# Decoding four-bit weights by chained parametric relus in halves of 768 columns, with the attention interleaved by feature block, in a post-norm transformer layer

### What does this kernel compute?

```python
# x: 8 x 256 x 512, 32 heads of 16 features; everything float32
def attention(x):
    q, k, v = (heads(x @ W.T + b) for W, b in ((Wq, bq), (Wk, bk), (Wv, bv)))
    scores = where(causal, q @ k.T / sqrt(16), -inf)
    return merge(softmax(scores) @ v) @ Wo.T + bo

def ffn(x):                      # hidden size 1792
    Wg, Wu, Wd = (NF4_CODE[q] * absmax_of_its_block_of_64 for q in (gate_q, up_q, down_q))
    return (silu(x @ Wg.T) * (x @ Wu.T)) @ Wd.T

x = layernorm(x + attention(x))
x = layernorm(x + ffn(x))
```

### What does the change do?

The decode becomes two chains of parametric relus on ACT: chain A of four and chain B of one, both from the codes, so five activations for each unit. DVE clamps A, joins B (with a floor) to it, and multiplies by the scales; POOL has no part in the decode. The codes land in the weight slot itself and are decoded in place, with one side buffer; every tile has its own slot, so nothing waits for `down` to free one. The scales arrive repeated from the host. The attention goes by four blocks of features: place, scores by query, maxima, with the projections and values between; the maxima go from SBUF to the query stack without DRAM; the value products write 32 rows each, and the sums come from a tile of ones. Normalising the heads is one operation over 128 rows. All matmuls that only keep TensorE busy around the first norm are gone. Norm, transposes and the first gate and up go by token half; the last three `down` steps come at the end.

```diff
-BEHIND = 2
-LEAD = 7
-WARM_START, WARM_NORM = 32, (48, 10, 16)
+WARM_START, WARM_NORM = 32, (0, 0, 0)
-ACT_STEPS = [('stage', 2, 0), ('line',), ('stage', 3, 0), ('stage', 2, 1), ('stage', 3, 1)]
-DVE_STEPS = [('join', 0), ('stage', 1, 0), ('join', 1), ('stage', 2, 2), ('join', 3)]
-POOL_STEPS = [("join", 2), ("scale",)]
+CHAIN_A = [(-0.08982729820991721, 1.0121376330134149, -1.3021566944951153),
+           (-1.0, 0.71081108749868, 0.8506528643671762),
+           (-1.0, 0.17567521174601866, 1.0422158664592946),
+           (-1.0, -0.2548280579262117, 2.272574725108702)]
+CLAMP = (-1.346251128626364, 0.2712260928805088)
+CHAIN_B = [(-0.30380719900131203, 2.402582146257253, 0.5885362050594898)]
+FLOOR, OFFSET = -0.5979924528446104, 0.05633101763088923
+HALVED = MT
+UNITS = [(tile, n * TILE // 2, TILE // 2) for tile in range(HALVED) for n in range(2)]
+UNITS += [(tile, 0, TILE) for tile in range(HALVED, MT)]
+HELD = 3
+HIDDEN = HELD + 2
+    BENDS = [("a", 0), ("b", 0), ("a", 1), ("a", 2), ("a", 3)]
+    def act_steps(self):
+        return [(u, *bend) for u in range(len(UNITS)) for bend in self.BENDS]
+    def dve_steps(self):
+        return [(u, step) for u in range(len(UNITS)) for step in ("clamp", "join", "scale")]
+    def bend(self, act, u, chain, n):
+        first = n == 0
+        scale, bias, slope = (CHAIN_A if chain == "a" else CHAIN_B)[n]
+        to = self.aside(u) if chain == "a" else self.place(u)
+        if first:
+            act.wait_ge(self.codes_loaded[u], 16)
+            if chain == "a" and u >= SIDES:
+                act.wait_ge(self.joined, u - SIDES + 1)
+            if chain == "b":
+                act.wait_ge(self.bent, self.bends(u, "a", 0))
+            of = self.place(u).bitcast(I32)
         else:
+            act.wait_ge(self.bent, self.bends(u, chain, n - 1))
+            of = to
+        self.nc.scalar.activation(to, of, ACT.Prelu, bias=bias, scale=scale, alpha=slope).then_inc(self.bent, 1)
+    def dve_step(self, dve, u, step):
+        to, aside = self.place(u), self.aside(u)
+        if step == "clamp":
+            dve.wait_ge(self.bent, self.bends(u, "a", len(CHAIN_A) - 1))
+            self.nc.vector.tensor_scalar(aside, aside, *CLAMP, ALU.max, ALU.min).then_inc(self.clamped, 1)
+        elif step == "join":
+            dve.wait_ge(self.clamped, u + 1)
+            self.nc.vector.scalar_tensor_tensor(to, to, FLOOR, aside, ALU.max, ALU.add).then_inc(self.joined, 1)
         else:
+            dve.wait_ge(self.joined, u + 1)
+            dve.wait_ge(self.scales_loaded[u % LOADED], 16 * (u // LOADED + 1))
+            self.nc.vector.scalar_tensor_tensor(to, to, OFFSET, self.scales[:, u % LOADED, 0:UNITS[u][2]], ALU.subtract,
+                                           ALU.mult, reverse0=True).then_inc(self.scaled, 1)
...
 FILLS = {
+    'act': [1, 1, 2, 2, 0, 1, 2, 2, 7, 1, 1, 0, 6, 0, 12, 0, 4, 1, 2, 0, 0, 0, 0, 0, 2, 0, 2, 0, 2, 0, 2, 0, 2, 0,
+         2, 0, 13, 4, 0, 4, 8, 8, 8, 7, 8, 8, 8, 7, 0, 0, 0, 0, 0],
+    'dve': [0, 0, 0, 2, 0, 0, 1, 2, 0, 0, 0, 0, 0, 1, 1, 1, 1, 0, 0, 0, 0, 0, 2, 0, 3, 0, 0, 0, 0, 0, 1, 1, 3, 0, 0,
+         0, 0, 0, 8, 3, 3, 0, 2, 1, 5, 4, 6, 4, 5, 5, 4, 5, 4, 6, 0, 0, 0, 0],
 }
...
+            def move_maxima(f):
+                act.wait_ge(rows_done, f + 1)
+                nc.scalar.activation(max_rows[:, f], ps_x[f % 2][0:ROWS, 0:P], ACT.Copy,
+                                     scale=-1.0).then_inc(rows_copied, 1)
...
+                for e in range(2):
+                    row = stack_q[64 * e + 3 * HD:64 * e + 3 * HD + 1, GROUP * f:GROUP * (f + 1)]
+                    act.dma_start(row.rearrange("p g (t n) -> p (g t) n", t=QT).bitcast(F32),
+                                  max_rows[ROWS // 2 * e:ROWS // 2 * (e + 1), f].bitcast(F32)).then_inc(max_loaded[f], 16)
...
+            def place_features(f):
+                if f:
+                    pe.wait_ge(reduced, GROUP * f)
...
+            def weigh(k):
+                f, a = divmod(k, 2)
+                pe.wait_ge(exp_done, 2 * k + 2)
...
+                for kind in range(2):
                     for keys in range(2):
+                        for i in range(2):
+                            for e in range(2):
+                                quarter = 2 * i + e
+                                rows = slice(32 * quarter, 32 * quarter + 32)
+                                left = ones[:, a] if kind else v[:, keys, f, quarter, a]
+                                done = nc.tensor.matmul(ps_o[f % 2][rows, L * kind + P * keys:L * (kind + 1)], left,
+                                                        pt[:, 2 * k % 4 + i, e, L * keys:L + P * keys],
+                                                        start=a == 0 and kind == 0 and keys == 0,
+                                                        stop=a == 1 and kind == 1 and keys == 1, skip_group_check=True)
...
+            for n in range(4):
+                project(n)
+            place_features(0)
+            project(4)
+            project(5)
+            for g in range(GROUP):
+                scores_by_query(g)
+            place_features(1)
...
+            scores_by_key(0)
+            scores_by_key(1)
+            turn_maxima(3)
+            for k in range(PAIRS // 2):
+                if k + 1 < PAIRS // 2:
+                    scores_by_key(2 * k + 2)
+                    scores_by_key(2 * k + 3)
+                weigh(k)
...
+            for t in range(QT):
+                turn_tokens(t)
+                pe.wait_ge(xt_copied, t + 1)
+                gate_up(0, slice(t * P, (t + 1) * P), t == QT - 1)
+            for j in range(1, MT):
                 gate_up(j)
+                if j <= MT - HELD:
+                    pe.wait_ge(hid_done, j)
+                    down(j - 1, 0)
+                    down(j - 1, 1).then_inc(down_done, 1)
             for t in range(QT):
+                for j in range(MT - HELD, MT):
+                    if t == 0:
+                        pe.wait_ge(hid_done, j + 1)
+                    done = down(j, t)
+                done.then_inc(added, 1)
```

More of the change, by code:

```diff
@@ L23 @@
 MT = M // P
-TASKS = H // 4
 PAIRS = H // 2
-HALF = PAIRS // 2
+GROUP = PAIRS // KT
 CAUSAL = P + L
-BEHIND = 2
-LEAD = 7
-OGROUP = 4
-VW = P + HD
-WARM_START, WARM_NORM = 32, (48, 10, 16)
+ROWS = 2 * GROUP * QT
+WARM_START, WARM_NORM = 32, (0, 0, 0)
 MASKED = -1.0e30
 EPS = 1e-5
[L40 to L46, removed]
@@ new lines, with table, bend, last_unit @@
+UNITS += [(tile, 0, TILE) for tile in range(HALVED, MT)]
+SIDES = 3
+LOADED = 3
+HELD = 3
+HIDDEN = HELD + 2
+def table(identity=False):
+    def bend(x, scale, bias, slope):
+        z = scale * x + bias
+        return np.where(z < 0, (1.0 if identity else slope) * z, z)
+    a = b = np.arange(16.0)
+    for layer in CHAIN_A:
+        a = bend(a, *layer)
+    for layer in CHAIN_B:
+        b = bend(b, *layer)
+    return OFFSET - np.clip(a, *CLAMP) - np.maximum(b, FLOOR)
+def last_unit(tile, columns):
+    return max(u for u, (of, start, _) in enumerate(UNITS) if of == tile and start < columns)
@@ new lines, with __init__, bends, place @@
+class Dequantiser:
+    def __init__(self, nc, sb, sem, slots, codes_in, scales_in):
+        self.nc, self.slots, self.codes_in, self.scales_in = nc, slots, codes_in, scales_in
+        self.scales = sb("scales", [P, LOADED, TILE], F32)
+        self.side = sb("side", [P, SIDES, TILE], F32)
+        self.codes_loaded = [sem(f"codes_loaded{u}") for u in range(len(UNITS))]
+        self.scales_loaded = [sem(f"scales_loaded{i}") for i in range(LOADED)]
+        self.bent, self.clamped, self.joined, self.scaled = sem("bent"), sem("clamped"), sem("joined"), sem("scaled")
+    BENDS = [("a", 0), ("b", 0), ("a", 1), ("a", 2), ("a", 3)]
[3 more added lines that the diff above has]
+        return [(u, step) for u in range(len(UNITS)) for step in ("clamp", "join", "scale")]
+    def bends(self, u, chain, n):
+        return len(self.BENDS) * u + self.BENDS.index((chain, n)) + 1
+    def place(self, u):
+        tile, start, width = UNITS[u]
+        return self.slots(tile)[:, start:start + width]
+    def aside(self, u):
+        return self.side[:, u % SIDES, 0:UNITS[u][2]]
+    def load_codes(self, sp, u):
+        tile, start, width = UNITS[u]
+        sp.dma_start(self.place(u).bitcast(I32), self.codes_in[tile, :, start:start + width]).then_inc(
+            self.codes_loaded[u], 16)
+    def load_scales(self, sp, u):
+        tile, start, width = UNITS[u]
@@ L123, in load_scales @@
         if u >= LOADED:
             sp.wait_ge(self.scaled, u - LOADED + 1)
[L126 to L136, removed]
@@ L153, in wait_slot @@
[L153 to L169, removed]
-        else:
[L171 to L198, removed]
-        else:
-            piece = self.piece[:, u % BUFFERS, i - 1]
-            self.wait_staged(dve, u, i, len(chain) - 1 - BOUNDED[i])
-            self.wait_joined(dve, u, JOINS["dve"][JOINS["dve"].index(i) - 1])
```

(170 more changed lines are left out.)

473 lines of the change are left out of this document (158 added, 315 removed).

### What does the profiler show before the change?

The page is one execution under the profiler, slowest core; times in us unless marked ns, Lnnn a source line. Parts: engine busy times, 40 slices in busy tenths (PEclk is TensorE's granted clock), DMA queues, the critical chain, the costliest instruction groups (busy, mean ns, idle before and its releaser), DMA issues.

```text
span 251.8 us, 2863 instructions; the slowest of 8 cores (248.8 to 251.8 us)
## 1 busy us (share of the span) xinstructions
PE 200.3 (80%) x876; PEld 138.5 (55%) x876; DVE 233.8 (93%) x262; ACT 147.6 (59%) x201; POOL 134.1 (53%) x88
## 2 busy tenths in 40 slices
PE   7399988487877979869599998979497879629690
PEld 6289944244466757734597765655364556315440
DVE  8956899899999999999999999999999999999635
ACT  2078798621675988786557776565466767642000
POOL 8905157505259826525826656666565565666001
PEclk9979999755589999988978888888868888875776
DMA  5999838563334542333343554554554444410002
GB/s 123 284 228 285 218 89 239 143 161 95 79 81 100 109 92 71 106 75 91 92 124 68 93 129 92 117 125 125 125 122 110 99 93 128 87 56 0 0 0 83
DMA packets 11407, 28.57 MB, mean 113 GB/s; under 512 B 1792, under 2 KB 2944, under 8 KB 11008
## 3 DMA queue, kind: packets, MB, share of 16 engines
q1 hardware_dynamic: 11168, 28.32, 45.6%
q10 hardware_dynamic: 224, 0.07, 0.1%
HBM read 27.82 MB, written 0.56 MB: 113 GB/s over the span
## 4 chain that ended last, share of the span: by engine, by line
DVE 60%; issue 18%; DMA 8%; PE 4%; SPq 4%; POOL 3%; ACTq 1%; ACT 1%; DVEq 1%; POOLq 0%
DVE sum L204 31%; DVE piece L190 17%; DMA codes<-q_codes 8%; DVE inverses L574 3%; DVE red L641 2%; PE ps_o L829 2%; DVE hid L667 2%; POOL sum L216 1%; PE ps_s L683 1%; SPq L127 1%; ACTq L519 1%; DVE stack_k L608 1%; DVE maxima L648 1%; DVE at_t L578 1%; ACT piece L176 1%
## 5 line engine op out<-in xcount | busy, mean ns | idle before, releaser
L216 POOL TENSOR_TENSOR sum<-sum,piece 128x768 f32<-128x768 f32 x27 | 59.3, 2198 | 97.3 <-DVE sum L204 97.3
L176 ACT ACTIVATE piece<-codes,fold_at 128x768 f32<-128x768 int32 x56 | 52.0, 929 | 54.3 <-POOL sum L216 47.1
L204 DVE SCALAR_TENSOR_TENSOR sum<-piece,sum 128x768 f32<-128x768 f32 x56 | 76.2, 1361 | 0.7
L176 ACT ACTIVATE piece<-piece,fold_at 128x768 f32<-128x768 f32 x56 | 49.9, 924 | 0.4 <-ACT max_rows L506 0.4
L190 DVE TENSOR_SCALAR piece<-codes 128x768 f32<-128x768 int32 x28 | 49.6, 1770 | 0.0
L204 DVE SCALAR_TENSOR_TENSOR sum<-codes,sum 128x768 f32<-128x768 int32 x28 | 34.7, 1241 | 3.0 <-ACT sum L168 3.0
L683 PE MATMUL ps_s<-xt,w_first 128*128 128x256 f32 x96 | 28.4, 459 | 9.3 <-POOL w_first L222 7.1
L683 PE MATMUL ps_s<-xt,w_rest 128*128 128x256 f32 x128 | 35.5, 441 | 0.0
L683 PEld LDWEIGHTS ps_s<-xt,w_rest 128*128 128x128 f32 x128 | 28.9, 226 | 9.9 <-issue 5.3
L222 POOL TENSOR_TENSOR w_rest<-sum,scales 128x768 f32<-128x768 f32 x16 | 32.8, 2048 | 1.1
L683 PEld LDWEIGHTS ps_s<-xt,w_first 128*128 128x128 f32 x96 | 21.6, 230 | 16.9 <-POOL w_first L222 5.4
(11 more groups left out here) (81 smaller groups left out, 246.9 us busy)
## 6 DMA issues: line engine op xcount, KB each, us to landing
codes<-q_codes SPq DMA_DIRECT2D x28, 384.0 KB, 4.6
scales<-absmax SPq DMA_DIRECT2D x56, 192.0 KB, 4.0
wk<-w_t SPq DMA_DIRECT2D x1, 1024.0 KB, 14.2
wv<-w_t SPq DMA_DIRECT2D x1, 1024.0 KB, 18.2
wo<-w_t SPq DMA_DIRECT2D x1, 1024.0 KB, 8.3
wq<-w_t SPq DMA_DIRECT2D x1, 768.0 KB, 8.7
x_in<-x_t SPq DMA_DIRECT2D x2, 256.0 KB, 4.2
y<-x_tok SPq DMA_DIRECT2D x1, 512.0 KB, 6.0
```

What stands on the lines that cost most here:

```text
L176: self.nc.scalar.activation(self.piece[:, u % BUFFERS, i - 1], source, ACT.Abs, bias=self.fold_at[:, n:n + 1], scale=self.magnitude(i) if ...
L204: self.nc.vector.scalar_tensor_tensor(total, piece, value, total, op, ALU.add).then_inc(self.joined["dve"], 1)
L216: operations.tensor_tensor(total, total, self.piece[:, u % BUFFERS, i - 1], ALU.add).then_inc(self.joined["pool"], 1)
```

### What were the times without the change?

| | |
|---|---|
| time, median of 3 | 253.47 us (252.87 to 254.53) |
| profiled execution, span of the slowest core | 251.8 us |
| PE busy, weight loads | 200.3 us (80%), 138.5 us (55%) |
| DVE busy | 233.8 us (93%), 262 instructions |
| ACT busy | 147.6 us (59%), 201 instructions |
| POOL busy | 134.1 us (53%), 88 instructions |
| DMA | 28.57 MB, mean 113 GB/s |
| mean granted PE clock of that core | 0.823 |

### Faster or slower?

The kernel now needs 21.3% less time.

The change makes the kernel faster: 200.22 us median (198.65 to 202.95) against 253.4 us (252.87 to 254.53), a ratio of 0.7875, 95% interval 0.7838 to 0.7912.

A forecast was written before the change was run, and what follows sets the result against it. VectorE was taken to bound the kernel before, ScalarE the one after: about 10 us to codes, 152 us work, 13 us waits, 28 us matmuls, 6 us last norm, together 209 us, range 197 to 225 us.

The forecast's parts named there:

- ScalarE as the next limit: Whole kernel after: VectorE leaves the chain at roughly 130 us and ScalarE, with 152 us of work, sets the pace.
- The main cause: Decode: VectorE's 177 us become one clamp and two joins for each of 28 units; GpSimd's 116 us vanish.
- The sum along ScalarE's queue: Whole kernel: about 10 us until codes land, 152 work, 13 waits, 28 matmuls, 6 last norm, together 209 us.
- The price of an activation: ScalarE's decode: 140 activations at 0.925 us each are 130 us, and 152 us with 22 us of other work.
- The waits: ScalarE's queue: about 13 us for reductions, row maxima and first norm in the attention, and chained activations following each other directly.
- The matmuls behind the decode: End of the feed-forward part: some four tiles of matmuls remain on TensorE at 7 us each, 28 us.
- slow outcome: Whole kernel: activations at 1.25 us for each of 140, with serial 32-row products, about 256 us; chance of slower 0.02.
- The attention: Attention part: should end near 100 to 110 us, a little earlier than before.
- the many 32-row products: Attention on TensorE: the uncertain part, adding about 20 us if they run one after another.

### Why was the prediction right, and which terms of its sum were off?

The prediction was 209 us (197 to 225); the kernel took 200.2 us against 253.4. The direction, the cause and ScalarE as the next limit were right. Three terms of the sum were off, by some 16 us too much, 8 us too little and 6 us too much, so that the sum came near is in part luck. That ScalarE would set the pace on every core was wrong: on cores with the lower clock TensorE has no gap.

**The main cause.** The prediction said that VectorE bounded the kernel before and that the new decode takes it off the path. The old kernel with nothing but the new decode took 208.4 us, a ratio of 0.823 to before (0.818 to 0.829) where the whole change has 0.788: 83% of the gain. It may be more: run again later the whole change took 208.2 us, about the same as the decode alone. In the feed-forward part VectorE had been busy for 103.6 of 107.7 us; with the new decode it was busy for 42 of 65.5 to 79.0 us.

**Why VectorE had been so dear.** The prediction counted 1.36 us for a join beside a busy GpSimd and 0.95 us without; the joins after took 0.956 us, the clamps 0.557 us, VectorE as a whole 122.1 us where about 130 was forecast. About half of what VectorE lost beside GpSimd was in clamps that read the codes, which the prediction does not mention: 2.16 us in the median before, 34 us more in all than 28 of 0.55 us, where the 84 joins took 31 us more than at 0.95 us each (estimates from the groups' sums). When GpSimd's addition alone was cut to one column in the old kernel, the same clamps took 0.55 us in the median, VectorE was busy 36.5 us less with the same 262 instructions, and the time was 220.5 us. So 33 us came without one VectorE instruction less. How much of those 33 us came through ScalarE's shorter wait for GpSimd (47.1 us before, 5.0 us then) is not separated.

**The sum along ScalarE's queue.** It was 10 us to the first codes, 152 us of work, 13 us of waits, 28 us for the matmuls behind the decode, 6 us for the norm. On the profiled core of 196.9 us the first Prelu starts at 11.3 us and the last ends at 167.4 us, which is 156.1 us for work and waits where 165 was forecast; TensorE ends at 189.5 us, 22 us later; 7.4 us remain for the norm.

- The price of an activation was mis-sized: 0.925 us was that of the old folds (Abs), the Prelu takes 0.839 us, 12 us less over 140 of them. The other 4 us between 152 us and the 135.5 us found in that stretch are mostly work of ScalarE ahead of it and behind it. The cause is the bias: the folds read it from a column of a tile, the Prelus have a constant. With the bias of the same Prelus put into a tile they took 0.930 us. The two kinds stood side by side in the profile of the kernel before too, for 512 columns: 0.594 us for a plain copy, 0.686 us for one with the bias from a tile. In the Trainium skill, ScalarE: Activation LUTs, section "What ACT_TABLE_LOAD costs", each such operand adds about 93 ns; the runs agree with 91 ns.
- The waits were mis-sized the other way: 21 us instead of 13 (156.1 us less the 135.5 us that ScalarE was busy in that stretch). The longest pieces are 5.0 us before the first exp, while row maxima travel to the query stack, and about 6 us in which ScalarE's queue issues those transfers.
- The matmuls behind the decode took 22 us, not 28: the 7 us for a tile was read at a granted clock near 0.8, and this core had 1.00 from 111.7 us to 184.4 us, where a tile took 5.2 us.

The prediction's slow outcome, activations of 1.25 us and the 32-row products one after another, was priced at 256 us. That sum leaves the products out: 209 us and 140 times 0.325 us are 254.5 us, and the 20 us named for them would have made it about 275 us. Neither condition came.

**Does ScalarE set the pace?** Only at full clock. With one bend of five cut to one column, a core with full clock in the feed-forward part (0.95 over the span) went from 187.1 to 178.7 us, and its stretch between first and last hidden product (silu of gate times up) from 72.6 to 63.5 us. A core whose clock in that stretch was 0.84 stayed at 75.5 against 75.9 us, TensorE busy all through in both. With a quarter of the gate and up matmuls left out the stretch was 72.3 us long on a core at 0.80: 55.4 us to the end of the decode, where the whole kernel at full clock took 55.6 us, and 16.9 us of matmuls behind it. So ScalarE's list makes this part 72.5 us long at full clock, of which 17 us are TensorE's tiles behind the decode, and TensorE's limit is about 63.5 us at 1.00 and 75.5 us at 0.84. They lie so close that the clock granted to a core decides which one holds. The prediction had taken one limit for the whole kernel. The unchanged kernel after, run again later, took 208.2 us (203.6 to 212.1), with cores between 0.81 and 0.95 in one execution.

The rows point to the place of ScalarE's steps in its queue, and not to their sum, as what made 72.5 us. With the new decode alone, in the old order, ScalarE was busy for even more of this part, 57.5 us, and at full clock it took 65.5 us with no gap on TensorE. There ScalarE does 6 steps ahead of each silu until nearly the end, and the silus come 5.2 us apart. The whole change puts 7 or 8 steps ahead of each until the decode ends, and they come 6.0 to 6.9 us apart. That the place alone explains the 7 us is argued from these rows; a list spread more evenly was not run in the kernel after.

**The attention.** It was forecast to end near 100 to 110 us, with the many 32-row products as the doubt. The last head was normalised at 97.4 us and the output projection ended at 102.2 us. The 256 product instructions were busy for 14.8 us, where 128 of full width had taken 24.6 us: four groups of 32 rows overlap, and the strongest way to a slow outcome did not come, neither in these products nor in the Prelus. In the Trainium skill, TensorE: Matmul & The Clock Gate, section "Part 3: Packing small matmuls — row/col tiling", such products run concurrently; 58 ns of busy time for each here, against 192 ns of the full-width ones, agrees.

**What stays open.** The new attention brings the first hidden product to 111.7 us, against 115.8 us with the old attention and the new decode, both at a clock of 0.88 to 0.89 up to there. What that is worth in the time of the whole kernel was not isolated: 200.2 and 208.4 us were measured at different times, the unchanged kernel after took 208.2 us at a third, and all three differ in how many cores had the lower clock. On cores with full clock the whole change took 191.9 to 196.9 us and the decode alone 188.3 to 194.0 us, so the few us won in the attention were lost again in the feed-forward part. (Run again, the whole change had such cores between 187.1 and 198.3 us.) What makes a core fall to the lower clock was not found either.

### What carries over to other kernels?

A long VectorE instruction in a profile may be a short one that stood behind GpSimd: compare the minimum with the median before counting operations, since here a clamp was 0.55 us alone and 2.16 us in the median. When the limit of one engine is removed, work out the next two limits at both clocks that the rows show, because 72.5 us for ScalarE and 63.5 or 75.5 us for TensorE meant that the same cut of work gave 9 us on one core and nothing on another. Look also at where an engine's steps stand in its queue: 57.5 us of ScalarE's work fitted into TensorE's 65.5 us where it was spread evenly. Compare such runs core by core, beside the unchanged kernel on the same chip at the same time; against a run from elsewhere the narrowed bend looked 3% slower, and beside it each core that had full clock in both was 8 us or more faster.

### What did the hardware show that was not expected?

The granted clock differs between cores of one die in one execution: in the unchanged kernel after cores 0 and 1 had 0.952 and 0.932, cores 2 and 3 had 0.823 and 0.811. In the feed-forward part the difference is 1.00 (the upper level, 2.4 GHz) against means of 0.82 to 0.84, and a `down` instruction takes 592 ns at the one and 698 ns at the other. On core 2 of that execution every stretch of 10 us from 120 to 170 us shows 0.81, between the two levels of 1.2 and 2.4 GHz. The Trainium skill, TensorE: Matmul & The Clock Gate, section "Part 1: The HAM clock gate (the "warmup" mystery)", tells of a peak-current limiter that takes a whole die to 13/16 of the clock. The 0.81 agrees with that, but here one half of a die was below for most of its feed-forward part and the other was not, so the measurement differs from the page in this.

Small transfers were late beside large ones. The row maxima (4 KB each) were issued from 57.9 us on; TensorE waited for the first of them until 68.2 us, while the token rows, a bias and units of codes and scales were issued from another queue. Its wait was 2.8 to 7.5 us on the eight cores. In the kernel before, which sent these rows through DRAM, each of the transfers landed after 2.5 to 4.4 us, and TensorE waited for them for 0.9 us. TensorE's wait in the kernel after, and the stretch from 58 to 68 us:

```profile
PE ps_s L589 <- DMA stack_q<-max_rows: 7.5, 1, 7.5
```

```profile
58.00:68.00 10.00, 2.38 (x20) 1.32 (x19) 9.28 (x12) 2.84 (x5) 1.25 (x1) 0.79 0.86 187
```

TensorE is busy for 2.4 of 10 us there while the DMA engines are at 86%. That the large loads are the cause is argued from these times, and later loads were not tried.
